# A fused adaLN, minGRU and ternary FFN layer: mixer banks read by ScalarE alone, VectorE work and loads in another order, the scale of FFN 1 in its row, absolute values by a bitwise and

### What is the reference?

```python
mod = silu(c) @ wmod                      # six vectors sa, ca, ga, sb, cb, gb; ga, gb kept 0.25 away from 0
h = layernorm(x) * (1 + ca) + sa
# mixer: f_pre, i_pre, h_pre = h @ W_f.T, h @ W_i.T, h @ W_h.T, each 1024x1024, plus biases
diff = softplus(-f_pre) - softplus(-i_pre)
log_f, log_i = -softplus(diff), -softplus(-diff)
# log_g(h_pre) is log(h_pre + 0.5) for h_pre >= 0, else log(sigmoid(h_pre))
h_scan = exp(log-space scan over the tokens of log_f and log_i + log_g(h_pre))
x = x + ga * h_scan
h = layernorm(x) * (1 + cb) + sb
def bitlinear(x, W, b):
    w_scale = mean(abs(W)); Wq = clip(round(W / w_scale), -1, 1) * w_scale
    x_scale = max(abs(x), over the channels of a token)
    xq = round(x * 127 / x_scale) * x_scale / 127
    return xq @ Wq.T + b
x = x + gb * bitlinear(gelu(bitlinear(h, W1, b1)), W2, b2)      # 1024 -> 4096 -> 1024
```

### Which lines change?

In the mixer ScalarE reads the h bank a second time and writes h + 0.5 as bf16 to SBUF (`GU`, in the space of the output and row buffers); VectorE takes the maximum of four steps in one instruction. A bank is then given back by ScalarE alone, one by one (`s_mx`). VectorE's mixer work runs by `n`, not by `m`, with its parts in another order; the statistics of the next tile stand one step later. The loads of the mixer weights wait for 6 modulation units, the 17th unit waits for the fourth mixer weight. The weight scale of FFN 1 goes into the row `BSX`, so that the scaling of a bank is a plain product. The maximum and minimum of the gelus become an and with 0x7FFF7FFF on 32-bit words, two bf16 each, into a buffer and two maxima, for four gelus at a time. The first 18 units of W2's second load go to `WB`.

```diff
-    sk_ = [Slot("sk0", HTB[1][:, 0:2048].bitcast(F32), (s_mix, 96)),
-           Slot("sk1", HTB[1][:, 2048:4096].bitcast(F32), (s_mix, 96)),
+    sg_ += [Slot(f"sg{i}", WB[:, i * 1024:(i + 1) * 1024], (s_f1, 32))
+            for i in (6, 7)]
+    sk_ = [Slot("sk0", HTB[1][:, 0:2048].bitcast(F32), (s_hm, 16)),
+           Slot("sk1", HTB[1][:, 2048:4096].bitcast(F32), (s_hm, 16)),
            Slot("sk2", SIL, (s_mod, 48))]
+
+    W2B_SLOT = (2, 3, 4, 5, 6, 7, 2, 3, 4, 5, 6, 7, 4, 5, 6, 7, 6, 7)
...
+        elif u[0] == "w2b" and u[1] < len(W2B_SLOT):
+            place(u, sg_[W2B_SLOT[u[1]]])
...
+            if u == ("mod", 16):
+                e.wait_ge(s_wm[3], 16)
             if u == ("w1a", 0):
-                e.wait_ge(s_wm[5], 16)
+                e.wait_ge(s_wm[6], 16)
             if free is not None:
                 e.wait_ge(free[0], free[1])
...
     def program_gpsimd(e):
         load_x(e, 0)
+        e.wait_ge(s_mod, 6)
         load_wm(e, 0)
         load_wm(e, 1)
-        e.wait_ge(s_mod, 10)
         load_wm(e, 2)
-        load_wm(e, 3)
         load_x(e, 1)
-        for i in range(4, 8):
+        for i in range(3, 8):
             load_wm(e, i)
         load_x(e, 2)
         e.wait_ge(s_mix, 30)
...
         e.wait_ge(s_mix, 3 * m + 1)
-        e.activation(kc(GH[s], c), PB[pb], AF.Sigmoid, bias=BHV[:, ch:ch + 1]
-                     ).then_inc(s_sh, 1)
+        e.activation(kc(GH[s], c), PB[pb], AF.Sigmoid, bias=BHV[:, ch:ch + 1])
+        e.activation(kc(GU[s], c), PB[pb], AF.Identity,
+                     bias=BH05[:, ch:ch + 1]).then_inc(s_mx, 1)
         if c == 0 and n >= 1:
             act_forget(e, n - 1)
         e.wait_ge(s_mix, 3 * m + 2)
         e.activation(kc(GF[s], c), PB[pb + 1], AF.Sigmoid,
-                     bias=BFV[:, ch:ch + 1])
+                     bias=BFV[:, ch:ch + 1]).then_inc(s_mx, 1)
         e.wait_ge(s_mix, 3 * m + 3)
         e.activation(kc(GI[s], c), PB[pb + 2], AF.Sigmoid,
-                     bias=BIV[:, ch:ch + 1]).then_inc(s_fi, 1)
+                     bias=BIV[:, ch:ch + 1]).then_inc(s_mx, 1)
 
...
         e.activation(B127, PB[6], AF.Identity)
-        e.activation((BSX if kind == "x" else BSH)[t % 2], PB[7], AF.Identity
-                     ).then_inc(s_row, 1)
+        if kind == "x":
+            e.wait_ge(s_ws, 1)
+            e.activation(BSX[t % 2], PB[7], AF.Identity, scale=WSV[:, 0:1]
+                         ).then_inc(s_row, 1)
+        else:
+            e.activation(BSH[t % 2], PB[7], AF.Identity).then_inc(s_row, 1)
...
-        for m in range(32):
...
+        for n in range(8):
+            t, h = n // 2, n % 2
+            if n == 7:
+                dve_wscale(e, dv, 0)
+            if n >= 1:
                 dve_diff(e, n - 1)
+            if n == 7:
+                dve_columns(e, dv, "x", 0)
+            if t < 3 and h == 0:
+                dve_square(e, t + 1)
+            if t < 3 and h == 1:
+                dve_z(e, t + 1)
+                dve_affine(e, dv, t + 1)
+            if n == 6:
                 e.wait_ge(s_mod, 40)
                 e.tensor_scalar(CB1, slot(4), 1.0, None, ALU.add
                                 ).then_inc(dv.sem, dv.one())
+            if n >= 6:
+                dve_z(e, n - 2)
+                dve_affine(e, dv, n - 2)
+            if n == 5 or n == 6:
+                dve_square(e, n - 1)
+            if n == 7:
+                dve_xquant(e, dv, 0)
+            if n == 1:
+                dve_sign_gate(e, dv, GA, 2)
+            if n >= 1:
+                dve_gate(e, n - 1)
+                dve_value(e, dv, n - 1)
+                dve_scan(e, dv, n - 1)
+                dve_residual(e, dv, n - 1)
+            if n == 0:
+                for j in range(16, 24):
+                    dve_mod(e, j)
+            if 2 <= n < 6:
+                for j in range(4):
+                    dve_mod(e, 16 + 4 * n + j)
+            if n == 6:
                 dve_xmax(e, dv, 0)
+            if t < 3 and h == 0:
+                dve_var(e, dv, t + 1)
+            if n == 5 or n == 6:
+                dve_var(e, dv, n - 1)
+            if n == 6:
                 dve_wsum(e, 0)
         dve_xmax(e, dv, 1)
...
+                    if i == 1:
+                        dve_gate(e, 7)
                     if i == 2:
                         dve_value(e, dv, 7)
                     if i == 3:
                         dve_scan(e, dv, 7)
                     if i == 4:
                         dve_residual(e, dv, 7)
-                if st == 1 and i >= 2:
-                    dve_hmax(e, dv, t, i - 2)
-                if i < 2 and b >= 1 and BLOCKS[b - 1][0] == 1:
-                    dve_hmax(e, dv, BLOCKS[b - 1][1], 30 + i)
+                if st == 1 and i >= 6 and i % 4 == 2:
+                    dve_hmax(e, t, i // 4 - 1)
+                if i == 2 and b >= 1 and BLOCKS[b - 1][0] == 1:
+                    dve_hmax(e, BLOCKS[b - 1][1], 7)
...
-    def dve_gate(e, m):
-        s, c, ch = (m // 4) % 2, m % 4, m % 8
-        e.wait_ge(s_sh, m + 1)
-        e.scalar_tensor_tensor(kc(GH[s], c), PB[3 * (m % 2)],
-                               BH05[:, ch:ch + 1], kc(GH[s], c), ALU.add,
-                               ALU.max).then_inc(s_g, 1)
+    def dve_gate(e, n):
+        s = n % 2
+        e.wait_ge(s_mx, 12 * n + 12)
+        e.tensor_tensor(GH[s], GU[s], GH[s], ALU.max).then_inc(s_g, 1)
...
-        e.scalar_tensor_tensor(bank, bank, WSV[:, 0:1], BSX[t % 2], ALU.mult,
-                               ALU.mult).then_inc(s_ev, 1)
-
-    def dve_hmax(e, dv, t, i):
-        h = H1[t % 2]
-        e.wait_ge(s_gelu, 32 * t + i + 1)
-        if i == 0:
+        e.tensor_tensor(bank, bank, BSX[t % 2], ALU.mult).then_inc(s_ev, 1)
+
+    def dve_hmax(e, t, g):
+        n = 8 * t + g
+        a = AB[n % 2]
+        e.wait_ge(s_gelu, 32 * t + 4 * g + 4)
+        if n >= 2:
+            e.wait_ge(s_hm, n - 1)
+        if t >= 2 and g == 0:
+            e.wait_ge(s_t2, HC)
+
+        e.tensor_scalar(a.bitcast(U32),
+                        H1[t % 2][:, g * 2048:(g + 1) * 2048].bitcast(U32),
+                        0x7FFF7FFF, None, ALU.bitwise_and).then_inc(s_ab, 1)
+        e.wait_ge(s_ab, n + 1)
+        if g == 0:
             if t >= 1:
                 e.wait_ge(s_tr, PREP[("h", t - 1)] + 1)
+            e.tensor_tensor(RM, a[:, 0:1024], a[:, 1024:2048], ALU.max
+                            ).then_inc(s_hm, 1)
             return
-        a = kc(h, 0) if i == 1 else RM
-        b = kc(h, 0) if i == 1 else RN
-        if i >= 2:
-            e.wait_ge(dv.sem, dv.n)
-        e.tensor_tensor(RM, a, kc(h, i), ALU.max).then_inc(dv.sem, dv.one())
-        e.tensor_tensor(RN, b, kc(h, i), ALU.min).then_inc(dv.sem, dv.one())
+        e.wait_ge(s_hm, n)
+        e.tensor_tensor(RM, RM, a[:, 0:1024], ALU.max).then_inc(s_hh, 1)
+        e.wait_ge(s_hh, 7 * t + g)
+        e.tensor_tensor(RM, RM, a[:, 1024:2048], ALU.max).then_inc(s_hm, 1)
 
     def dve_hfold(e, dv, t):
-        e.wait_ge(dv.sem, dv.n)
-        e.scalar_tensor_tensor(RM, RN, -1.0, RM, ALU.mult, ALU.max
-                               ).then_inc(s_mf, 1)
```

More of the change, by code:

```diff
@@ L9 @@
 F8 = mybir.dt.float8e4
+U32 = mybir.dt.uint32
 AF = mybir.ActivationFunctionType
@@ L65, in build_nc @@
     TB = [sb(f"TB{i}", [128, 1024], BF16) for i in range(2)]
-    OUTS = [sb(f"OUTS{i}", [128, NT], F32) for i in range(2)]
+    OUT2 = sb("OUT2", [128, 2 * NT], F32)
+    OUTS = [OUT2[:, 0:NT], OUT2[:, NT:2 * NT]]
     BSX = [sb(f"BSX{i}", [128, NT], F32) for i in range(2)]
-    BSH = [sb(f"BSH{i}", [128, NT], F32) for i in range(2)]
+    BSH2 = sb("BSH2", [128, 2 * NT], F32)
+    BSH = [BSH2[:, 0:NT], BSH2[:, NT:2 * NT]]
     DG = sb("DG", [128, NT], F32)
@@ L71, in build_nc @@
     B127 = sb("B127", [128, NT], BF16)
-    RM = sb("RM", [128, NT], BF16)
-    RN = sb("RN", [128, NT], BF16)
+    RM = sb("RM", [128, 2 * NT], BF16)
     MB = sb("MB", [128, NT], BF16)
@@ L133, in build_nc @@
     GH = [WB[:, 4096:5120].bitcast(BF16), WB[:, 5120:6144].bitcast(BF16)]
+    GU = [OUT2.bitcast(BF16), BSH2.bitcast(BF16)]
     XQ = [Q0, HTB[0], HTB[0], HTB[0]]
+    AB = [HTB[1][:, 0:2048], HTB[1][:, 2048:4096]]
     LXM = DG.bitcast(BF16)
@@ L154, in build_nc @@
     s_mix = sem("mix")
-    s_sh = sem("sh")
-    s_fi = sem("fi")
+    s_mx = sem("mx")
     s_g = sem("g")
+    s_ab = sem("ab")
+    s_hm = sem("hm")
     s_ln = sem("ln")
@@ L244, in build_nc @@
     RING = {}
-    freed = [(s_fi, 31, s_g, 31)] * 3 + [(s_fi, 32, s_g, 32)] * 3
+    freed = [(s_mx, 91 + g) for g in range(6)]
     n_r = 0
@@ L266, in round_ticks @@
     def round_ticks(kind, t):
-        first = {("x", 1): -1, ("h", 0): 1, ("x", 2): 8, ("h", 1): 18,
-                 ("x", 3): 8, ("h", 2): 18, ("h", 3): 1}[(kind, t)]
+        first = {("x", 1): -1, ("h", 0): 3, ("x", 2): 8, ("h", 1): 18,
+                 ("x", 3): 8, ("h", 2): 18, ("h", 3): 3}[(kind, t)]
         return first, first + 3, first + 4, first + 7, first + 7
```

(75 more changed lines are left out.)

### What did one profiled run look like?

The page is one execution under the profiler, slowest core; times in us unless marked ns, Lnnn a source line. Parts: engine busy times, 40 slices in busy tenths (PEclk is TensorE's granted clock), DMA queues, the critical chain, the costliest instruction groups (busy, mean ns, idle before and its releaser), DMA issues.

```text
span 908.0 us, 10028 instructions; the slowest of 8 cores (896.1 to 908.0 us)
## 1 busy us (share of the span) xinstructions
PE 713.8 (79%) x3004; PEld 305.3 (34%) x3004; DVE 659.7 (73%) x1085; ACT 380.8 (42%) x505; POOL 8.8 (1%) x20
## 2 busy tenths in 40 slices
PE   2039489779778665477896784999996999999997
PEld 0014134334333222122343231444442444444443
DVE  1754487795979598799989989869967459966221
ACT  1114465976694456179885362533320023300000
POOL 1100000000000000000000000000000000000000
PEclk9559789968777677689999896999998999999999
DMA  8999906666432021399777255840000000000001
GB/s 159 330 222 205 271 3 131 196 204 205 145 95 91 1 76 40 91 314 318 251 258 243 95 179 164 246 136 1 1 13 24 35 23 1 1 35 36 35 35 46
DMA packets 32884, 112.52 MB, mean 124 GB/s; under 512 B 3776, under 2 KB 4032, under 8 KB 32832
## 3 DMA queue, kind: packets, MB, share of 16 engines
q1 hardware_dynamic: 30528, 101.40, 35.1%
q0 software_dynamic: 2304, 10.49, 7.1%
HBM read 113.97 MB, written 8.39 MB: 135 GB/s over the span
## 4 chain that ended last, share of the span: by engine, by line
PE 44%; DVE 24%; DMA 13%; issue 12%; ACT 6%; DVEq 1%; SPq 1%; ACTq 0%
PE PB L429 17%; PE PB L415 14%; DMA WA<-modU 10%; PE PB L380 9%; DVE PB L950 3%; DVE RM L964 2%; DVE RN L965 2%; DVE TB L882 2%; DVE WB L850 2%; ACT TB L588 1%; PE PB L442 1%; DVE X L863 1%; DMA HT<-w2U 1%; DVE HT L804 1%; PE PB L445 1%
## 5 line engine op out<-in xcount | busy, mean ns | idle before, releaser
L380 PE MATMUL PB<-HT,R 128*128 128x512 bf16 x768 | 199.3, 429 | 64.7 <-DVE HT L817 47.5
L429 PE MATMUL PB<-R,WB 128*128 128x512 bf16 x1024 | 231.8, 389 | 11.8 <-DVE WB L885 11.8
L415 PE MATMUL PB<-HT,WA 128*128 128x512 bf16 x768 | 168.4, 382 | 0.0
L429 PEld LDWEIGHTS PB<-R,WB 128*128 128x128 fp8e4 x1024 | 101.7, 100 | 140.3 <-issue 26.8
L380 PEld LDWEIGHTS PB<-HT,R 128*128 128x128 bf16 x768 | 81.9, 107 | 180.5 <-issue 139.6
L616 ACT ACTIVATE R<-PB,CPF 128x512 bf16<-128x512 f32 x128 | 87.5, 684 | 97.9 <-DVE PB L950 97.7
L950 DVE SCALAR_TENSOR_TENSOR PB<-PB,WSV,BSX 128x512 f32<-128x512 f32 x128 | 96.3, 755 | 14.6 <-PE PB L415 14.4
L415 PEld LDWEIGHTS PB<-HT,WA 128*128 128x128 fp8e4 x768 | 75.5, 98 | 91.9 <-issue 2.8
L415 PE MATMUL PB<-WB,WA 128*128 128x512 bf16 x256 | 66.1, 412 | 30.2 <-DVE WA L885 30.2
L990 DVE SCALAR_TENSOR_TENSOR OUTS<-PB,GBW,BSH 128x512 f32<-128x512 f32 x32 | 24.0, 749 | 83.3 <-PE PB L429 83.1
L757 DVE SCALAR_TENSOR_TENSOR WA<-WA,SIL 128x1024 f32<-128x1024 f32 x40 | 48.5, 1222 | 40.2 <-DMA WA<-modU 40.2
(11 more groups left out here) (120 smaller groups left out, 631.7 us busy)
## 6 DMA issues: line engine op xcount, KB each, us to landing
WA<-modU SPq DMA_DIRECT2D x40, 512.0 KB, 14.7
WA<-w1U SPq DMA_DIRECT2D x36, 512.0 KB, 6.2
WB<-w2U SPq DMA_DIRECT2D x32, 512.0 KB, 5.5
WB<-w1U SPq DMA_DIRECT2D x28, 512.0 KB, 6.8
HT<-w2U SPq DMA_DIRECT2D x22, 512.0 KB, 5.0
out_img<-OUTS SPq DMA_DIRECT2D x32, 256.0 KB, 2.5
R<-wm POOLq DMA_DIRECT2D x8, 768.0 KB, 27.9
SIL<-w2U SPq DMA_DIRECT2D x10, 512.0 KB, 5.1
```

Of the source, the lines that this page charges most:

```text
L380: mm = e.matmul(PB[3 * (m % 2) + g], WF[:, c * 3072 + g * 1024 + k * 128: c * 3072 + g * 1024 + (k + 1) * 128], kc(HTB[t % 2], k), start=( ...
L415: mm = e.matmul(bank, W1Q[:, i * 1024 + k * 128: i * 1024 + (k + 1) * 128], kc(XQ[t], k), start=(k == 0), stop=(k == KC - 1))
L429: mm = e.matmul(bank, W2Q[:, d * 4096 + c * 128: d * 4096 + (c + 1) * 128], kc(H1[t % 2], c), start=(c == 0), stop=(c == HC - 1))
```

### How fast was the old version?

| | before |
|---|---|
| time, median of 3 (lowest to highest) | 905.82 us (904.28 to 906.43) |
| the profiled execution, its own time | 909.56 us |
| span of its slowest core (of all cores) | 908.0 us (896.1 to 908.0) |
| busy: TensorE, VectorE, ScalarE | 713.8 us (79%), 659.7 us (73%), 380.8 us (42%) |
| moved by DMA | 112.52 MB, mean 124 GB/s |
| chain that ended last | PE 44%; DVE 24%; DMA 13%; issue 12%; ACT 6% |

### Faster or slower?

Change in run time: -2.7%.

The kernel takes 880.62 us (median of 4, 880.11 to 908.93) against 905.25 us before: ratio 0.9726, 95% interval 0.9706 to 0.9745, 24.6 us faster.

A forecast was written before the change was run, and what follows sets the result against it. The prediction took the mixer as bound by no engine alone, three in-order engines waiting for each other, and VectorE as pacing the first two FFN 1 blocks. 19 + 3 + 12 + 4 - 7 = 31 us gave 875 us, range 849 to 902.

The forecast's parts named there:

- First step: Mixer: up to 38 us of VectorE time come free; half reaches the path as TensorE's banks stop waiting for VectorE, 19 us.
- The low clock: Mixer, two 60 us stretches: TensorE's clock granted at 0.74 and 0.75, read as three in-order engines waiting for each other.
- The order of VectorE: Mixer's end: residuals and quantization lie closer together before the first ternary weight, 7 us given back.
- The FFN terms: FFN: gains of 3 us for scaling, 12 us in two FFN 1 blocks that VectorE paces, 4 us for W2 loads.
- 3 us for the scaling: Scaling of a bank: each of 755 ns should lose some 50 ns, 3 us over 64.
- 12 us for the extrema: First two FFN 1 blocks, paced by VectorE: and plus two maxima 2.6 us, not 3.4, per four gelus; 6 us per block.
- 4 us for W2: First FFN 2 block: loads into WB return about 4 us of ScalarE's 8.8 us wait for W2 in HT.
- The rival: Mixer: ScalarE paces, VectorE delays its forget gates; nothing free there, FFN gains half, about 912 us; slower given 0.10.

### Why was the prediction right, and where its sum was not?

The forecast was 875 us in 849 to 902 us, faster; the kernel takes 880.62 us. Direction and size hold, the parts do not. That the sum came near the measured gain (31 us forecast, 24.6 us measured) is in good part luck: two terms were counted too high, by 11 us (the release of the banks) and 13 us (the FFN), and VectorE's new order, counted as a loss of 7 us, brought 8 us.

**The main cause** is that in the mixer TensorE no longer stands in front of VectorE's layer norm. In the order before, VectorE computed the affine of the next tile (the norm's last pass) behind scan and residual and the squares behind value and modulation product; TensorE, in order, stood for them. TensorE's waits in the mixer, first input left out, us, mean of the 8 cores of each trace; the first column is the mixer of before, in a kernel with the FFN part of the change alone, with all cores at a granted clock of 0.87 to 0.89 in it; the second is the kernel before with only ScalarE's second read, which gives the banks back; the third has all of the change but the FFN part:

| wait for | mixer of before | second read alone | mixer part whole | kernel after |
|---|---|---|---|---|
| VectorE: affine | 11.2 | 14.2 | 0 | 0 |
| VectorE: squares | 13.6 | 15.6 | 0.1 | 0 |
| VectorE: weight sum | 10.9 | 8.8 | 5.3 | 5.1 |
| VectorE: gate | 2.8 | 0 | 0 | 0 |
| VectorE: the rest | 3.6 | 3.3 | 0 | 0 |
| ScalarE | 14.1 | 14.2 | 31.2 | 28.1 |
| sum | 56.3 | 56.0 | 36.5 | 33.1 |

The waits for VectorE fall from 42 to 5 us, and 14 of the 37 us that this frees come back as waits for ScalarE. In the trace before, core 0, 262 to 276 us, it looks like this:
```profile
262.67 2.29 DVE L834 TENSOR_TENSOR R<-R 128x2048 f32<-128x2048 f32 x1 [4.26 <-ACT R L565]
265.84 0.75 DVE L827 SCALAR_TENSOR_TENSOR WB<-PB,BH,WB 128x512 bf16<-128x512 f32 x1 [0.88 <-ACT WB L550]
267.71 2.29 DVE L841 SCALAR_TENSOR_TENSOR R<-R,WB 128x2048 f32<-128x2048 f32 x1 [1.12 <-ACT R L570]
269.92 1.22 DVE L757 SCALAR_TENSOR_TENSOR WA<-WA,SIL 128x1024 f32<-128x1024 f32 x1
...
271.06 2.36 DVE L790 TENSOR_TENSOR HT<-X 128x2048 bf16<-128x2048 bf16 x2
```
The squares (L790) stand behind a gate, the value and a modulation product, with 4.26 + 0.88 + 1.12 us of waiting for ScalarE in between; TensorE waited 5.1 us for them. Moving the norm back behind scan and residual, all else as after, brought back a wait of 11.0 us for the affine on its slowest core and ended the mixer 11.5 us later (892.86 us); putting the statistics one step earlier brought waits for squares back and ended it 12 us later (888.0 us). The order has two halves, products earlier and their use later; without one of them 12.2 or 7.4 us of the kernel's 24.6 us are gone. In the kernel's time the order is worth 8 us on top of the second read, no more than the second read alone (8.1 us), because the passage to FFN 1 takes part of it back; the FFN part alone is worth 5.7 us. The new order without the second read was not tried.

**First step: half of VectorE's freed 38 us (24.0 us of gates, 24.0 us of standing in front of them, less 9.8 us of new maxima) reaches the path because the banks no longer wait for the gate, 19 us.** This step failed. With ScalarE's second read alone the kernel gained 8.1 us, and TensorE's idle time in the mixer stayed (56.4 us beside 57.1 us of the old mixer on the same chip): it had waited 2 to 4 us for the gate, and went on to wait longer for affine and squares. The error was to read VectorE's 24.0 us of idle time in front of its gates as time of the path. Idle time belongs to the engine that stands; what it costs is told by who waits for that engine, and there the gate was one of the smallest entries. The low clock that the prediction named as a sign (0.74 and 0.75) was that of core 0; core 5 had 0.83 in both stretches.

**The order of VectorE** stood in the sum only as a loss of 7 us at the mixer's end. That loss is there: from the last mixer matmul to the first of FFN 1 it is 21.6 us after and 15.4 us before (cores 2 to 5), 6 us. But with the mixer part whole the kernel gained 16.2 us, so order and loads brought 8 us net over the second read alone: a gain of 23 us inside the mixer, less 11 us in the passage (which the second read alone had brought down to 10.1 us) and 4 us at its start. The load order is no part of the gain: with the old one, all else as after, the kernel takes 879.65 us. The passage in the kernel after, VectorE, 300 to 323 us:
```profile
300.64 2.28 DVE L945 TENSOR_TENSOR WB<-WB,B 128x4096 f16<-128x4096 bf16 x1
303.03 1.23 DVE L949 TENSOR_SCALAR WB<-WB 128x4096 bf16<-128x4096 f16 x1
304.17 1.22 DVE L836 TENSOR_TENSOR WB<-OUT,WB 128x2048 bf16<-128x2048 bf16 x1
305.50 2.29 DVE L848 SCALAR_TENSOR_TENSOR WB<-WB 128x2048 f32<-128x2048 f32 x1
307.90 4.81 DVE L857 TENSOR_TENSOR_SCAN WB<-WB,CAR 128x512 f32<-128x512 f32 x4
...
313.10 2.74 DVE L870 SCALAR_TENSOR_TENSOR X<-WB,GAt,X 128x512 bf16<-128x512 f32 x4
...
321.94 0.69 DVE L892 TENSOR_SCALAR WA<-TB 128x1024 fp8e4<-128x1024 bf16 x1
```
TensorE's last mixer matmul starts at 301.3 us. Maximum, value, scan and residual of the seventh group (L836 to L870), 11.6 us, and behind them the passes for the token scale of the next tile (315.8 to 321.5 us) stand between the quantized tile (304.3 us) and the first ternary weight (L892), and TensorE waits 21.2 us for that weight.

**The FFN terms: 3 us for the scaling, 12 us for the extrema, 4 us for W2, 19 us in all.** The FFN part alone measured 5.7 us. The prices were right or better: 692 for 755 ns, and 2.07 for 3.35 us per four gelus, 10 us of VectorE per block by the instructions' own times. What failed is that VectorE paces these blocks. Its busy time in the first two, in which neighbours that overlap count once, fell by 17 us (158.0 to 140.8 us), but FFN 1 of tiles 0 and 1 got only 7 us shorter (171.5 to 164.3 us). In the traces ScalarE still stood for the loads of W1 (20.8 us before, 21.0 us after), and VectorE now waited longer for TensorE's banks (2.1 to 5.8 us) and ScalarE's rounding (7.4 to 8.2 us); no run takes these waits away one by one, so which of them holds the blocks is not shown. In the first FFN 2 block the loads were no gain: 14.8 us of waiting for W2 after, 12.8 us before.

The Trainium skill, "VectorE: DVE Perf Modes", section "Mode 2×_2P — use both read ports for one tensor", says that an operation with one tensor in SBUF can run at two 32-bit elements per cycle and one with two 32-bit tensors only at one. The trace agrees: the and on 1024 32-bit words took 684 ns, the product of two f32 tensors of 1024 took 1222 ns.

**The rival, that ScalarE with 22 us more paces the mixer,** did not come: the kernel with the second read alone is 8.1 us faster, not slower. (Its 912 us does not follow from the terms given with it: half of the FFN's 19 us gained and 7 us lost make 903 us.) The reads are there (32 at 0.71 us, 22.6 us), and after the change most of what TensorE still waits for in the mixer is ScalarE, 28.1 of 33.1 us as a mean of the cores, 25.6 us of it up to the end of an added read; in the mixer of before it was 14.1 of 56.3 us.

What stays open: the mixer part and the FFN part measured alone add up to 21.9 us, the whole to 24.6 us, within the intervals. How much of the second read's 8.1 us is the clock (0.88 to 0.89 in the mixer) and how much the release of banks one by one was not tried.

### What carries over to other kernels?

Before the freed time of an engine is counted, list what the bounding engine waits for, by tile: here 24 us of idle time at a gate hid 2.4 us of waiting, and the products that did hold TensorE stood elsewhere in the same program. In an in-order program put what another engine waits for ahead of what only this engine needs, and put its use later; one without the other gave back 12.2 or 7.4 us of the 24.6 us. Work that was taken off the critical stretch by gathering it reappeared here at the stage's end, where the passage grew by 6 us.

### What was not expected of the hardware?

An and with a constant on 1024 32-bit words (2048 bf16 absolute values) took 684 ns of VectorE, little over half of the 1222 ns of a product on 2048 bf16. A product of a PSUM bank with a row (two tensors) took 692 ns, with a further per-partition scale 755 ns. ScalarE's reads of the h bank took longer after the change, 686 to 689 ns for a sigmoid before and 699 to 705 ns after, over the 8 cores; the cause was not tried.
